# Four column strips for the first pass's projection, and the experts' TensorE program written out

## The chip, the cores and the metric

The kernel runs on one core of a Trainium2 chip. The core has a matrix engine (TensorE, PE in the profile; PEld is its weight load), VectorE (DVE), ScalarE (ACT), GpSimd (POOL), and SyncE (SP), which here only issues DMAs. The metric is the device time of one launch in microseconds; lower is better.

## The reference

The model is a state-space mixer followed by a mixture of experts, each between layer norms, with residuals. The shapes are B, L, D = 4, 2048, 512, S = 16 states, 16 experts of width 2048 and 512 tokens each.

```
def mixer(x):
    xn = layernorm(x) * ln_g + ln_b
    x_proj, z = split(xn @ W_in.T + b_in);  z = silu(z)
    dt = clip(exp(log_dt), 1e-4, 1)
    B_proj = x_proj @ W_B.T * dt.mean()              # (B, L, S)
    A_mean = exp(t * log_A).mean(over D)             # one decay curve per state
    x_mean = causal_conv(B_proj, A_mean)             # along L, per state
    y = (x_mean @ W_C.T + D_skip * x_proj) * z
    return y @ W_out.T + b_out + x

def ffn(x):
    xn = rmsnorm(x) * norm_weight
    probs = softmax(xn @ router_weight.T + router_bias)
    idx = top_k(logits.T, 512)                       # each expert takes its 512 best tokens
    y = gelu(xn[idx] @ fc1.T + fc1_bias) @ fc2.T + fc2_bias
    return scatter_add(y * gates) / scatter_add(gates)

x = x + layernorm(mixer(layernorm(x)))
x = x + layernorm(ffn(layernorm(x)))
```

## The kernel before

It runs in stages, each a block of five programs, one per engine, that meet in semaphores: `prepare` (weights, decay curves, first pass over x, convolution), `mixer` (second pass), `choose` (the experts' tokens) and `experts`. The order on each engine is the order in which its program is written. Loops go through the helper `peeled(eng, count, body)`: it writes the first and the last turn out and puts the turns between into a loop of the engine (`Fori`), in which counts that a wait needs come from registers.

**The first pass** in `prepare` takes x in 16 groups of 512 tokens (GROUPS), four groups to a batch, with `peeled` over the four batches: batches 1 and 2, groups 4 to 11, are the loop. For each group VectorE takes statistics (`stats`), GpSimd makes mean and scale from them (`normalise`, L417 to L425) and centres half of the group (`centre`, L431); ScalarE centres the other half (L330). TensorE turns the centred tiles (`turn`, L611, 16 transposes), ScalarE copies them from the banks to `at` (L340), and SP writes `at` to DRAM as `x_turned` (L286) and loads x for the group four ahead (L255). TensorE then projects: four matmuls (L620) with the weights `wbxt`, 16 columns each, over the four parts of D, adding up in 16 partitions of bank 6 or 7. Here `wbxt` is W_B and W_in joined. VectorE adds the bias and reverses the tokens into `bp` (L533, 16 partitions), TensorE turns `bp` with four small transposes (L629), and VectorE copies them into `xtok` (L537), which the convolution reads. On TensorE the order for group g is: projection of g, turning of g+1, turning of bp of g.

Around the pass stand TensorE's preparations (L581, L590: small matmuls in fp32) and, behind it, the turning of the mixer's weights and the convolution, for which SP loads `raw` (the Toeplitz rows) from the last batch on.

**The experts.** All engines' programs run over PAIRS = 8 pairs of experts with `peeled`: pair 0, a loop of six turns, pair 7. An expert has 16 steps f. TensorE does `up` (12 matmuls), for f > 0 `down` of the step before (12 matmuls), and at f = 1 and 2 the list of the next expert's tokens (`make_list`, L1353, 16 matmuls, and `fold_list`, L1360). All of `up` and `down` go through the helper `three` (L1325): every product is three fp32r matmuls of split operands.

Of the kernel before, what the change touches and what calls it, by code (L numbers as in the profile page):

```python
# [27 lines left out]
ALU = mybir.AluOpType  # L28
ACT = mybir.ActivationFunctionType
AX_X = mybir.AxisListType.X  # L30

P = 128
B, L, D = 4, 2048, 512
S = 16
# [3 lines left out]
GT = 4  # L38
GROUP = GT * P
GROUPS = N // GROUP  # L40
DT = D // P
# [13 lines left out]
BLK = 32  # L55
# [34 lines left out]
def peeled(eng, count, body):  # L90

    body(0)
    with eng.Fori(1, count - 1) as i:
        body(i)
    body(count - 1)
# [86 lines left out]
def prepare(nc, c, xf, A_log, W_B, W_C, D_skip, log_dt, W_in, b_in, W_out, b_out, ln_g, ln_b,  # L182
# [3 lines left out]
    with ExitStack() as ctx:  # L186
        sb = lambda name, shape, dt=F32: ctx.enter_context(nc.sbuf_tensor(name, shape, dt))
# [6 lines left out]
        g_col, b_row = sb("g_col", [P, DT]), sb("b_row", [P, D])  # L194
# [3 lines left out]
        step_q, step_r = sb("step_q", [P, DQ]), sb("step_r", [P, DR])  # L198
        dt_sum = sb("dt_sum", [P, 1])
        zero_pad = sb("zero_pad", [S, PAD])  # L200
        wbt, wbx, wbxt = sb("wbt", [P, DT, S]), sb("wbx", [S, D]), sb("wbxt", [P, DT, S])
        bias_b = sb("bias_b", [S, 1])
        six = sb("six", [P, 2, GT, 6])
        mv = sb("mv", [P, 2, GT, 2])
        small = sb("small", [P, 2, 6, GT])
        bp = sb("bp", [S, 2, GROUP])
        xtok = sb("xtok", [P, S, 2 * LT, B])
        xs = sb("xs", [P, 2, 2, LT, 2, B], F32R)
        cv = sb("cv", [64, 2, CHUNK])
        at = c.at_in  # L210
# [26 lines left out]
        PARTS = 4  # L237
        parts = [slice(i * TOEP // PARTS, (i + 1) * TOEP // PARTS) for i in range(PARTS)]
        HALF = GT // 2
        CONSTS = 8  # L240

        jobs = []
        for h in range(2):
# [148 lines left out]
        def _(pool):  # L392
            own = Chain(pool, pool_own, consts)
# [4 lines left out]
            pool.memset(c.minus_half[:], -0.5).then_inc(consts, 1)  # L398
            pool.memset(c.router_b[:], 0.0).then_inc(consts, 1)
            pool.memset(zero_pad[:], 0.0).then_inc(consts, 1)  # L400
            pool.memset(xtok[:], 0.0).then_inc(consts, 1)
            pool.iota(step_q[:], [[DR, DQ]], base=0, channel_multiplier=0,
                      allow_small_or_imprecise_dtypes=True).then_inc(consts, 1)
# [56 lines left out]
        def _(dve):  # L460
            own = Chain(dve, dve_own, consts)
# [21 lines left out]
            for o, st, n in ((pe_, step_q, DQ), (qe, step_r, DR)):  # L483
                dve.tensor_tensor(o[:], ea[:].unsqueeze(2).to_broadcast([P, DT * S, n]),
                                  st[:].unsqueeze(1).to_broadcast([P, DT * S, n]), ALU.mult).then_inc(decay_in, 1)
            dve.wait_ge(wb_done, 1)
            dve.tensor_copy(wbt[:].rearrange("p t s -> p (t s)"), c.bank[4][:, 0:DT * S]).then_inc(wb_ready, 1)

# [11 lines left out]
            stats(0, 1)  # L500
            dve.wait_ge(wbx_done, 1)
            dve.tensor_copy(wbx[:], c.bank[5][0:S, :]).then_inc(wbx_ready, 1)
            dve.tensor_copy(bias_b[:], c.bank[4][0:S, 256:257]).then_inc(wbx_ready, 1)
            dve.wait_ge(wbx_done, 2)
            for i in range(DT):
                dve.tensor_scalar(wbxt[:, i], c.bank[4][:, i * S:(i + 1) * S], g_col[:, i:i + 1], None, ALU.mult
                                  ).then_inc(wbx_ready, 1)
            dve.wait_ge(amean_done, 1)
            for h in range(2):
# [14 lines left out]
            def batch(b):  # L524
                for g in range(GT):
                    group, slot = b * GT + g, g % 2
                    if not (isinstance(b, int) and b == B - 1 and g >= GT - 2):
                        stats(*((b, g + 2) if g < GT - 2 else (b + 1, g + 2 - GT)))
                    elif g == GT - 2:
                        late_weights()  # L530
                    dve.wait_ge(proj_done, group + 1)
                    need(dve, ptok_done, group - 1)
                    dve.tensor_scalar(backwards(bp[:, slot].rearrange("s (t k) -> s t k", t=GT)),  # L533
                                      c.bank[6 + slot][0:S, :].rearrange("s (t k) -> s t k", t=GT), bias_b[:, 0:1],
                                      None, ALU.add).then_inc(proj_ready, 1)
                    dve.wait_ge(ptok_done, group + 1)
                    dve.tensor_copy(xtok[:, :, LT + GT * g:LT + GT * g + GT, b],  # L537
                                    c.bank[4 + slot][:, 0:GT * S].rearrange("p (t s) -> p s t", t=GT)
                                    ).then_inc(ptok_ready, 1)
# [9 lines left out]
            for n, (_, scale, head, tail) in enumerate(jobs):  # L549
                dve.wait_ge(w_head, n + 1)  # L550
                if scale is None:
                    ins = dve.tensor_tensor(tail, c.bank[n % 4][:], f32(head), ALU.subtract)
                else:
                    ins = dve.scalar_tensor_tensor(tail, c.bank[n % 4][:], scale, f32(head), ALU.mult, ALU.subtract)
# [19 lines left out]
        def _(pe):  # L574
            pe.wait_ge(consts, CONSTS)
            pe.wait_ge(loaded, LOADS)
            for i in range(DT):
                ins = pe.transpose(c.bank[4][:, i * S:(i + 1) * S], wbn[:, i * P:(i + 1) * P], c.ident[0:S, 0:S])
# [9 lines left out]
            for s in range(S):  # L588
                for d in range(DT):
                    ins = pe.matmul(c.bank[6 + s // 8][0:DQ, (s % 8) * DR:(s % 8 + 1) * DR], pe_[:, d * S + s], qe[:, d * S + s],  # L590
                                    start=(d == 0), stop=(d == DT - 1))
            ins.then_inc(amean_done, 1)
            pe.wait_ge(biased, DT)
            for i in range(DT):
                ins = pe.matmul(c.bank[4][0:S, 256:257], wbt[:, i], c.bias_in[:, i:i + 1], start=(i == 0), stop=(i == DT - 1))
            ins.then_inc(wbx_done, 1)
            pe.wait_ge(wbx_ready, 2)
            for i in range(DT):
                ins = pe.transpose(c.bank[4][:, i * S:(i + 1) * S], wbx[:, i * P:(i + 1) * P], c.ident[0:S, 0:S])
# [14 lines left out]
            def batch(b):  # L614
                for g in range(GT):
                    group, slot = b * GT + g, g % 2
                    pe.wait_ge(at_ready, GT * (group + 1))
                    need(pe, proj_ready, group - 1)
                    for d in range(DT):
                        ins = pe.matmul(c.bank[6 + slot][0:S, :], wbxt[:, d], at[:, slot, d], start=(d == 0), stop=(d == DT - 1))  # L620
                    ins.then_inc(proj_done, 1)
                    if g < GT - 1:
                        turn(b, g + 1)
                    elif not isinstance(b, int) or b < B - 1:
                        turn(b + 1, 0)
                    need(pe, proj_ready, group + 1, consts)
                    need(pe, ptok_ready, group - 1, consts)
                    for t in range(GT):
                        ins = pe.transpose(c.bank[4 + slot][:, t * S:(t + 1) * S], bp[:, slot, t * P:(t + 1) * P],  # L629
                                           c.ident[0:S, 0:S])  # L630
                    ins.then_inc(ptok_done, 1)
            turn(0, 0)
            pe.wait_ge(wbx_ready, 2 + DT)
# [5 lines left out]
            for n, (sources, _, _, _) in enumerate(jobs):  # L639
                need(pe, w_tail, n - 3)  # L640
                for i, src in enumerate(sources):
                    ins = pe.transpose(c.bank[n % 4][:, i * P:(i + 1) * P], src, c.ident[:])
# [598 lines left out]
def experts(nc, c, fc1_weight, fc2_weight, fc2_bias, of):  # L1241
    with ExitStack() as ctx:
# [51 lines left out]
        PAIRS = E // 2  # L1294
# [26 lines left out]
        def _(pe):  # L1321
# [43 lines left out]
            def pair(i):  # L1365
                for j in range(2):
                    e = 2 * i + j
                    for f in range(FT):
                        up(e, j, f)
                        if not final(e):  # L1370
                            if f == LIST_AT:
                                make_list(e + 1)
                            if f == LIST_AT + 1:
                                fold_list(e + 1)
                        if f > 0:
                            down(e, f - 1)
                    down(e, FT - 1)
            peeled(pe, PAIRS, pair)

        @block.scalar  # L1380
        def _(act):
# [374 lines left out]
```

## Time and profile before

| | |
|---|---|
| median of 3 runs | 2460.13 us (2459.79 to 2461.14) |
| the profiled execution | 2459.34 us, its span 2457.6 us |
| PE busy | 2238.7 us, 91% of the span |
| PEld busy | 1785.8 us, 73% |
| DVE busy | 1718.1 us, 70% |
| ACT busy | 997.5 us, 41% |
| POOL busy | 1069.5 us, 44% |
| DMA, mean over the span | 157 GB/s |

The span is the time from the first to the last instruction of the profiled execution. Busy shares are means over stages that differ: in the experts PE is busy all the time, in the stage that chooses tokens hardly at all, and in the first pass PE, DVE, POOL and the DMA engines are all busy for most of it. So each stage has to be read by itself, by the waits in it.

### The profile page before, as it was taken

How to read it: one execution, taken by the hardware profiler on the slowest of the kernel's cores; microseconds unless marked ns; L12 is line 12 of the kernel's file. 1: busy time of each engine (PE TensorE's matmuls, PEld its weight loads, DVE VectorE, ACT ScalarE, POOL GpSimd, SP SyncE). 2: the span in 40 equal slices, each digit the busy share in tenths (PEclk: the TensorE clock that was granted, in tenths of full speed). 3: DMA queues.
4: the chain of work that ended last, by engine and by line, in shares of the span. 5: the costliest groups of instructions: out<-in, count | busy, mean ns of one | idle time of the engine just before them, and what ended most of it. 6: DMA issues, size and time to landing. Idle time of an engine off the chain costs nothing.

```text
span 2457.6 us, 34837 instructions
## 1 busy us (share of the span) xinstructions
PE 2238.7 (91%) x10455; PEld 1785.8 (73%) x10455; DVE 1718.1 (70%) x3184; ACT 997.5 (41%) x1669; POOL 1069.5 (44%) x1263
## 2 busy tenths in 40 slices
PE   7988999999999720499999999999999999999996
PEld 3477777777777610388888888888888888888885
DVE  6674565656556478577788788778777778778775
ACT  4563232232333200244445454455455444545442
POOL 5712455454645430335346335435534534543523
PEclk9999999999999955699999999999999999999998
DMA  8975454544543110877779768868778777976870
GB/s 288 330 253 197 157 179 159 179 160 160 174 145 142 68 46 13 146 124 166 155 141 188 152 137 173 173 131 171 161 165 150 162 161 140 186 154 136 172 156 34
DMA packets 380354, 386.04 MB, mean 157 GB/s; under 512 B 34576, under 2 KB 300832, under 8 KB 374080
## 3 DMA queue, kind: packets, MB, share of 16 engines
q1 hardware_dynamic: 349904, 298.53, 52.6%
q0 software_dynamic: 27328, 84.41, 11.5%
q8 instruction: 88, 1.44, 0.3%
q10 hardware_dynamic: 2992, 1.32, 0.2%
q14 instruction: 42, 0.34, 0.1%
HBM read 265.04 MB, written 119.13 MB: 156 GB/s over the span
## 4 chain that ended last, share of the span: by engine, by line
PE 57%; DVE 1%; issue 1%; POOL 1%; DMA 0%; ACT 0%; POOLq 0%; DVEq 0%
PE bank L1325 57%; PE bank L1353 1%; POOL e_xe L1640 1%; POOL out_dram L1688 0%; DVE e_both L1522 0%; DVE e_six L1548 0%; DMA e_xe<-xn,e_idx_part 0%; DVE e_hot_hi L1471 0%; DVE e_xet L1465 0%; DVE e_xt L1460 0%; DVE e_done L1557 0%; DVE e_done L1554 0%; ACT e_xet L1406 0%; DVE e_hot_tok L1478 0%; DVE e_fold L1561 0%
## 5 line engine op out<-in xcount | busy, mean ns | idle before, releaser
L1325 PE MATMUL bank<-e_xet,e_w 128*128 128x512 f32 x3072 | 737.4, 390 | 38.3 <-DVE e_xet L1465 34.4
L1325 PE MATMUL bank<-e_w,e_hr 128*128 128x512 f32 x3072 | 738.7, 390 | 0.0
L1325 PEld LDWEIGHTS bank<-e_xet,e_w 128*128 128x128 f32 x3072 | 577.2, 188 | 160.3 <-issue 40.5
L1325 PEld LDWEIGHTS bank<-e_w,e_hr 128*128 128x128 f32 x3072 | 574.6, 188 | 118.2
L1393 ACT ACTIVATE e_h<-bank,b 128x512 f32<-128x512 f32 x256 | 176.5, 689 | 713.6 <-issue 492.9
L1454 DVE TENSOR_TENSOR e_hr<-e_h,e_hr 128x512 fp32r<-128x512 f32 x256 | 177.6, 694 | 307.9 <-ACT e_hr L1395 307.5
L775 PE MATMUL bank<-m_xt,w_in 128*128 128x512 f32 x1536 | 373.8, 399 | 6.1 <-DVE m_xt L958 6.1
L1640 POOL DMA_INDIRECT e_xe<-xn,e_idx_part x256 | 299.9, 1171 | 156.3 <-issue 128.4
L775 PEld LDWEIGHTS bank<-m_xt,w_in 128*128 128x128 f32 x1536 | 288.0, 189 | 74.2 <-DVE m_xt L958 6.3
L1659 POOL DMA_INDIRECT rows<-e_both,e_idx_acc x60 | 60.3, 1006 | 351.6 <-DVE e_both L1522 338.6
L1386 ACT CAST e_w<-e_w1t 128x512 fp32r<-128x512 f32 x256 | 158.2, 618 | 120.6 <-DVE e_w2t L1441 120.5
L775 PE MATMUL bank<-w_out,m_yr 128*128 128x512 f32 x768 | 189.5, 403 | 2.3 <-DVE m_yr L1014 2.2
L1437 DVE STREAM_TRANSPOSE e_w1t<-e_w1n 128x512 uint32<-128x512 uint32 x256 | 180.2, 704 | 5.4 <-DMA e_w2n<-in_L_ffn_fc_weight_dram 5.4
L1447 DVE TENSOR_TENSOR e_w<-e_w1t,e_w 128x512 fp32r<-128x512 f32 x256 | 175.4, 685 | 1.8
L1449 DVE TENSOR_TENSOR e_w<-e_w2t,e_w 128x512 fp32r<-128x512 f32 x256 | 175.5, 686 | 0.0
L775 PEld LDWEIGHTS bank<-w_out,m_yr 128*128 128x128 f32 x768 | 143.3, 190 | 43.8 <-DVE m_yr L1014 10.5
L1441 DVE STREAM_TRANSPOSE e_w2t<-e_w2n 128x512 uint32<-128x512 uint32 x256 | 171.4, 669 | 0.0
L1395 ACT CAST e_hr<-e_h 128x512 fp32r<-128x512 f32 x256 | 158.9, 621 | 8.2
L1387 ACT CAST e_w<-e_w2t 128x512 fp32r<-128x512 f32 x256 | 157.9, 617 | 0.0
L864 ACT ACTIVATE m_v<-m_v,m_small 128x512 f32<-128x512 f32 x64 | 47.0, 804 | 239.7 <-POOL m_small L914 239.7
L1696 POOL TENSOR_TENSOR e_done<-e_done,e_both 128x512 f32<-128x512 f32 x60 | 77.4, 1291 | 139.9 <-ACT e_done L1401 139.8
L911 POOL TENSOR_SCALAR m_small<-m_mv 128x4 f32<-128x4 f32 x16 | 3.2, 198 | 264.3 <-DVE m_mv L1036 264.3
(247 smaller groups left out, 2486.1 us busy)
## 6 DMA issues: line engine op xcount, KB each, us to landing
e_w1n<-in_L_ffn_fc_weight_dram SPq DMA_DIRECT2D x256, 256.0 KB, 7.2
e_w2n<-in_L_ffn_fc_weight_dram SPq DMA_DIRECT2D x256, 256.0 KB, 8.1
raw<-decay SPq DMA_DIRECT2D x16, 1088.0 KB, 5.6
rows<-m_zero SPq DMA_DIRECT2D x16, 1056.0 KB, 5.4
xg<-in_L_attn_x_dram SPq DMA_DIRECT2D x16, 1024.0 KB, 7.2
x_turned<-at_in SPq DMA_DIRECT2D x16, 1024.0 KB, 4.9
at_in<-x_turned SPq DMA_DIRECT2D x16, 1024.0 KB, 5.4
m_xg<-in_L_attn_x_dram SPq DMA_DIRECT2D x16, 1024.0 KB, 7.5
```

Source lines behind the costliest of these rows:

```text
L775: ins = pe.matmul(bank, w, m, start=first_mm and n == 0, stop=last_mm and n == len(ops) - 1)
L1325: ins = pe.matmul(bank, w, m, start=first_mm and n == 0, stop=last_mm and n == len(ops) - 1)
L1386: act.copy(w1[0][:, f % 4], w1t[:, f % 2]).then_inc(w1_head, 1)
L1387: act.copy(w2[0][:, f % 4], w2t[:, f % 2]).then_inc(w2_head, 1)
L1393: act.activation(h[:, f % 2], c.bank[4 + f % 2][:], ACT.Gelu, bias=c.b1[:, e, f:f + 1]).then_inc(h_ready, 1)
L1395: act.copy(hr[0][:, f % 2], h[:, f % 2]).then_inc(h_head, 1)
L1437: dve.transpose(blocks_turned(w1t[:, f % 2]).bitcast(U32), w1n[:, q % 2].rearrange("p (i k) d -> p k i d", k=Q)[:, k].rearrange("p i (c a) ...
L1441: dve.transpose(w2t[:, f % 2].rearrange("p (n b) -> p n b", b=BLK).bitcast(U32), w2n[:, q % 2, :, k * BLK:(k + 1) * BLK].bitcast(U32)).the ...
L1447: dve.tensor_tensor(w1[1][:, f % 4], w1t[:, f % 2], f32(w1[0][:, f % 4]), ALU.subtract).then_inc(w1_tail, 1)
L1449: dve.tensor_tensor(w2[1][:, f % 4], w2t[:, f % 2], f32(w2[0][:, f % 4]), ALU.subtract).then_inc(w2_tail, 1)
L1454: dve.tensor_tensor(hr[1][:, f % 2], h[:, f % 2], f32(hr[0][:, f % 2]), ALU.subtract).then_inc(h_tail, 1)
L1640: pool.indirect_dma_start(out=xe[:, n], out_offset=None, in_=xn_parts, in_offset=at, bounds_check=DT * N - 1).then_inc(xe_in, 16)
```

## The change

Two edits, which touch different stages.

In the first pass each of the four projection matmuls writes a strip of its own: 32 columns (the 16 of `wbxt` and 16 of zeros), partitions 32 d to 32 d + 31 of the bank, with nothing added up between them. VectorE's bias add then covers 128 partitions (`bias_b` is zero outside the first 16). The small transposes become matmuls against `fold_b`, a matrix of zeros and ones that sums the four strips while it turns them. `fold_b` is made once by VectorE from the identity; GpSimd zeroes `wbxt` and `bias_b` ahead of `xtok`.

In the experts TensorE's program no longer goes through `peeled`: all 8 pairs are written out. The other engines' programs stay as they are.

```diff
-        wbt, wbx, wbxt = sb("wbt", [P, DT, S]), sb("wbx", [S, D]), sb("wbxt", [P, DT, S])
-        bias_b = sb("bias_b", [S, 1])
+        wbt, wbx, wbxt = sb("wbt", [P, DT, S]), sb("wbx", [S, D]), sb("wbxt", [P, DT, BLK])
+        bias_b = sb("bias_b", [P, 1])
+        fold_b = sb("fold_b", [P, S])
...
-        bp = sb("bp", [S, 2, GROUP])
+        bp = sb("bp", [P, 2, GROUP])
...
+            pool.memset(wbxt[:], 0.0).then_inc(consts, 1)
+            pool.memset(bias_b[:], 0.0).then_inc(consts, 1)
             pool.memset(xtok[:], 0.0).then_inc(consts, 1)
...
+            own.then(dve.tensor_reduce(fold_b[:], c.ident[:].rearrange("p (d k) -> p k d", d=DT)[:, 0:S], AX_X, ALU.add))
             dve.wait_ge(wb_done, 1)
...
                     dve.tensor_scalar(backwards(bp[:, slot].rearrange("s (t k) -> s t k", t=GT)),
-                                      c.bank[6 + slot][0:S, :].rearrange("s (t k) -> s t k", t=GT), bias_b[:, 0:1],
+                                      c.bank[6 + slot][:].rearrange("s (t k) -> s t k", t=GT), bias_b[:, 0:1],
                                       None, ALU.add).then_inc(proj_ready, 1)
...
                     for d in range(DT):
-                        ins = pe.matmul(c.bank[6 + slot][0:S, :], wbxt[:, d], at[:, slot, d], start=(d == 0), stop=(d == DT - 1))
+                        ins = pe.matmul(c.bank[6 + slot][BLK * d:BLK * (d + 1), :], wbxt[:, d], at[:, slot, d], start=True, stop=True)
...
                     for t in range(GT):
-                        ins = pe.transpose(c.bank[4 + slot][:, t * S:(t + 1) * S], bp[:, slot, t * P:(t + 1) * P],
-                                           c.ident[0:S, 0:S])
+                        ins = pe.matmul(c.bank[4 + slot][:, t * S:(t + 1) * S], bp[:, slot, t * P:(t + 1) * P], fold_b[:],
+                                        start=True, stop=True)
...
-            peeled(pe, PAIRS, pair)
+            for i in range(PAIRS):
+                pair(i)
```

On TensorE, the first groups of the first pass, before (the sizes are those of the output; the line numbers of the changed kernel lie 4 higher from here on):

```order
L590 MATMUL bank<-qe,pe_ 32x64 x64
L595 MATMUL bank<-bias_in,wbt 16x1 x4
L599 MATMUL bank<-ident,wbx 128x16 x4
L611 MATMUL bank<-ident,cen 128x128 x16
L620 MATMUL bank<-at_in,wbxt 16x512 x4
L611 MATMUL bank<-ident,cen 128x128 x16
L629 MATMUL bank<-ident,bp 128x16 x4
```

The same place in the changed kernel:

```order
L594 MATMUL bank<-qe,pe_ 32x64 x64
L599 MATMUL bank<-bias_in,wbt 16x1 x4
L603 MATMUL bank<-ident,wbx 128x16 x4
L615 MATMUL bank<-ident,cen 128x128 x16
L624 MATMUL bank<-at_in,wbxt 32x512 x4
L615 MATMUL bank<-ident,cen 128x128 x16
L633 MATMUL bank<-fold_b,bp 128x16 x4
```

Nothing moves: the four projections write 32 partitions each in place of 16, and the four matmuls on bp read fold_b in place of the identity.

On TensorE, the end of pair 0 and the start of the loop over pairs, before (REGISTER_ALU and ISA rows work out the counts for waits):

```order
L1325 MATMUL bank<-e_w,e_hr 128x512 x24
L93 UNCONDITIONAL_BRANCH
L93 ISA
L71 REGISTER_ALU
L1333 ISA
L1325 MATMUL bank<-e_xet,e_w 128x512 x12
L1330 REGISTER_ALU
L1325 MATMUL bank<-e_xet,e_w 128x512 x12
L1350 REGISTER_ALU
L71 REGISTER_ALU
L1353 MATMUL bank<-e_hot_tok,e_hot_hi 128x128 x16
```

The same place in the changed kernel, from pair 0 to pair 1:

```order
L1329 MATMUL bank<-e_w,e_hr 128x512 x24
L1329 MATMUL bank<-e_xet,e_w 128x512 x24
L1357 MATMUL bank<-e_hot_tok,e_hot_hi 128x128 x16
L1329 MATMUL bank<-e_w,e_hr 128x512 x12
L1329 MATMUL bank<-e_xet,e_w 128x512 x12
L1364 MATMUL bank<-e_blocks_out,e_fold 128x32
```

The branch and the register work are gone, and so is the jump back at the loop's end; the matmuls keep their order.

## Rows read from the trace of the kernel before

**Rows 1.** The page's chain that ended last, shares of the span by line.
```profile
PE bank L1325 57%; PE bank L1353 1%; POOL e_xe L1640 1%; POOL out_dram L1688 0%; DVE e_both L1522 0%; DVE e_six L1548 0%; DMA e_xe<-xn,e_idx_part 0%; DVE e_hot_hi L1471 0%; DVE e_xet L1465 0%; DVE e_xt L1460 0%; DVE e_done L1557 0%; DVE e_done L1554 0%; ACT e_xet L1406 0%; DVE e_hot_tok L1478 0%; DVE e_fold L1561 0%
```

**Rows 2.** The chain in order of time, experts: start us, length us, what.
```profile
1028.34 0.91 PE bank L1353 x16
...
1116.52 0.91 PE bank L1353 x16
...
1375.64 0.74 issue
...
2268.35 0.91 PE bank L1353 x16
```

**Rows 3.** Waits of PE, 1100 to 2436 us: waiter, releaser, total, times, longest.
```profile
PE bank L1325 <- issue: 3.9, 5, 0.9
```

**Rows 4.** Timeline, one cycle: start, length, instruction [idle before <-releaser].
```profile
85.49 0.19 POOL L417 TENSOR_SCALAR small<-mv 128x4 f32<-128x4 f32 x1 [0.65 <-DVE mv L472]
...
85.71 1.73 PEld L611 LDWEIGHTS bank<-ident,cen 128*128 128x128 f32 x16 [0.85 <-issue]
85.71 1.97 PE L611 MATMUL bank<-ident,cen 128*128 128x128 f32 x16
...
85.91 0.74 DVE L533 TENSOR_SCALAR bp<-bank,bias_b 16x512 f32<-16x512 f32 x1 [0.72 <-PE bank L620]
86.53 2.05 ACT L340 COPY at_in<-bank 128x512 f32<-128x512 f32 x4 [3.08 <-PE bank L611]
...
87.61 0.42 PE L629 MATMUL bank<-ident,bp 16*128 16x16 f32 x4
...
88.17 0.27 DVE L537 COPY xtok<-bank 128x64 f32 x1 [1.53 <-PE bank L629]
88.36 2.47 DVE L469 BATCH_NORM_STATS2 six<-xg 128x6 f32<-128x512 f32 x4
...
88.64 3.61 PE L620 MATMUL bank<-at_in,wbxt 128*16 128x512 f32 x8 [0.61 <-ACT at_in L340]
...
89.58 1.52 POOL L431 TENSOR_SCALAR cen<-xg,small 128x512 f32<-128x512 f32 x2 [0.32 <-POOL inv_std L425]
...
91.47 0.19 POOL L417 TENSOR_SCALAR small<-mv 128x4 f32<-128x4 f32 x1 [0.37 <-issue]
...
92.18 1.97 PE L611 MATMUL bank<-ident,cen 128*128 128x128 f32 x16
92.28 0.74 DVE L533 TENSOR_SCALAR bp<-bank,bias_b 16x512 f32<-16x512 f32 x1 [0.96 <-PE bank L620]
```

**Rows 5.** SP's timeline in the first pass, issues of x_turned.
```profile
30.83 0.36 SPq L286 DMA_DIRECT2D x_turned<-at_in  x1
...
56.40 0.36 SPq L286 DMA_DIRECT2D x_turned<-at_in  x1
...
107.88 0.34 SPq L286 DMA_DIRECT2D x_turned<-at_in  x1
...
126.89 0.33 SPq L286 DMA_DIRECT2D x_turned<-at_in  x1
```

**Rows 6.** GpSimd's timeline, first groups, ahead of the loop.
```profile
28.83 0.19 POOL L417 TENSOR_SCALAR small<-mv 128x4 f32<-128x4 f32 x1
...
33.89 0.19 POOL L417 TENSOR_SCALAR small<-mv 128x4 f32<-128x4 f32 x1
```

**Rows 7.** Waits of all engines, 25 to 150 us, GpSimd's own pauses.
```profile
POOL small L417 <- issue: 2.0, 4, 0.6
```

**Rows 8.** TensorE's timeline, small fp32 matmuls ahead of the first pass.
```profile
12.78 0.59 PE L581 MATMUL bank<-dtc,ones 128*128 128x4 f32 x2
...
19.36 7.33 PE L590 MATMUL bank<-qe,pe_ 128*32 128x64 f32 x128
```

**Rows 9.** Stretches: length, busy us of PE, PEld, DVE, ACT, POOL, clock, DMA, GB/s.
```profile
30.00:56.00 26.00, 23.42 (x113) 10.99 (x112) 14.96 (x41) 14.53 (x26) 19.85 (x40) 1.00 0.93 318
56.00:108.00 52.00, 46.90 (x225) 22.06 (x226) 30.83 (x82) 28.05 (x50) 35.45 (x71) 1.00 0.95 325
```

More of the change, by code:

```diff
@@ L239, in prepare @@
         HALF = GT // 2
-        CONSTS = 8
+        CONSTS = 10
         jobs = []
@@ L502, in _ @@
             dve.tensor_copy(wbx[:], c.bank[5][0:S, :]).then_inc(wbx_ready, 1)
-            dve.tensor_copy(bias_b[:], c.bank[4][0:S, 256:257]).then_inc(wbx_ready, 1)
+            dve.tensor_copy(bias_b[0:S, :], c.bank[4][0:S, 256:257]).then_inc(wbx_ready, 1)
             dve.wait_ge(wbx_done, 2)
             for i in range(DT):
-                dve.tensor_scalar(wbxt[:, i], c.bank[4][:, i * S:(i + 1) * S], g_col[:, i:i + 1], None, ALU.mult
+                dve.tensor_scalar(wbxt[:, i, 0:S], c.bank[4][:, i * S:(i + 1) * S], g_col[:, i:i + 1], None, ALU.mult
                                   ).then_inc(wbx_ready, 1)
```

## The prediction

> **What bounds the kernel now.** I read the chain of waits first. It puts 57% of the span on one line, the experts' matmul helper [rows 1]: there TensorE runs without a gap except where its own program turns. In the chain in order of time the list matmuls L1353 come once per expert and so mark the expert's period: 1028.34 to 1116.52 is 88.18 us, with no gap. From the first to the last of them there are 14 periods in 1240.01 us [rows 2], and 14 x 88.18 is 1234.5, so 5.5 us are lost somewhere (5.4 with the digit that rounding hides: most of the undisturbed periods read 88.19). TensorE's waits name the place: five waits "issue", 3.9 us in all [rows 3], the first of them at 1375.64, between expert 3 and expert 4 [rows 2], that is, at the first jump back of the loop over pairs (first pair and last pair stand outside it, six turns, five jumps back). The rest of the 5.4 us is the slower restart behind each jump. Nothing else shows in that stage, so what is won there goes to the end.
>
> The other place is the first pass. SP's issues of x_turned mark its beat: 30.83 to 126.89, 15 intervals, 96.06 us, 6.4 us each [rows 5]. Followed through one cycle [rows 4], the beat is a ring of TensorE and ScalarE: projection of group g from 88.64, turning of group g+1 from 92.18 (3.54 later), ScalarE's first copy 0.82 after the turning starts (85.71 to 86.53), four copies 2.05, next projection 0.06 after the last. 3.54 + 0.82 + 2.05 + 0.06 = 6.47, which is the distance of the two turnings (85.71 to 92.18).
>
> **Part 1: the experts written out.** Five jumps back go; the matmuls, their order and all other engines' programs stay. The straight parts that exist today (first pair, entry into the loop, last pair) run at the same 88.18 us period, so a longer straight program has no cost that the trace shows. Who is late next: VectorE and ScalarE keep their loops and their own jumps. VectorE jumps after its last add of the expert, and the hidden tail it owes next is wanted only after two groups of 12 matmuls and the list, over 6 us later (an expert has 32 such groups in 88.18 us, 2.7 each, and the list takes 0.91 [rows 2]); ScalarE has as long. A jump of the kind TensorE shows, 1.1 us (5.4 / 5), hides there. Worth: **-5.4 us**, with the bounds 0 (the stall comes back elsewhere) and -5.5.
>
> **Part 2: the projection in four strips.** Today four matmuls add into the same 16 columns. Each is two records of TensorE, 8 records in 3.61 us, about 0.43 each [rows 4]. The change gives each matmul its own 32 columns and its own partitions of the bank. No row of this trace shows matmuls on different columns side by side, so the cost is bounded: 8 places x 0.43 = 3.54 if they go one after another as now, 2 places (0.95 with a tail of 0.1) if all four strips run together. I take 5 places, 2.25 us: TensorE starts its matmuls in order, the two records of one matmul use the same columns and follow each other, but the second of one strip can run beside the first of the next. That is -1.29 on the ring. The Trainium skill ("TensorE: Matmul & The Clock Gate", Packing small matmuls) reports 2.38 times for three column strips; an estimate by it would be some 1.5 us here and, as the next paragraph shows, would leave the sum nearly as it is.
>
> With that the ring needs 6.47 - 1.29 = 5.18, and other rings come up. The folding first: four transposes of 16 partitions, 0.42 us [rows 4], become four full fp32 matmuls against fold_b, each of two records as the projection's are. By the weight loads of the turning, 16 in less than 1.97 us, 0.11 to 0.12 each [rows 4], 8 records are about 1.0 us. The bounds are the small matmuls L590 (128 in 7.33 us, 8 x 0.057 = 0.46) and the cold L581 (0.59 for 2, so 2.4) [rows 8]; I take 1.0, since the weights have the turning's shape. VectorE's bias add goes from 16 to 128 partitions with the same 512 elements each: I take its 0.74 as it is. Now each ring per group:
> - TensorE alone: 2.25 + 1.97 + 1.0, with the hand-overs some 0.2: 5.4.
> - VectorE with TensorE: from the copy to xtok (88.17) to the end of the statistics (92.28 - 0.96 idle = 91.32) 3.15, bias add 0.74, fold 1.0, hand-overs 0.05, 0.1 and 0.14: 5.2.
> - GpSimd: outside the loop the normalisation starts at 28.83 and 33.89, 5.06 apart with no wait [rows 6]. Inside the loop over batches (groups 5 to 12, eight intervals) the waits against registers cost more: 85.49 to 91.47 is 5.98, with 0.37 "issue" [rows 4]; the four such pauses have a mean of 0.5 [rows 7], so 6.1.
> - the DMA engines: 2.10 MB per group. At 325 GB/s they are 0.95 busy [rows 9]; if a share of 1 were the limit, 342 GB/s would allow 6.1 per group. The loads of x run about two groups ahead, so over a few groups a lag of under 3 us is not waited for.
>
> So the new beat is 6.1 in the eight loop intervals (GpSimd, with the DMA just beside it) and 5.4 in the first four (TensorE); for the last three, where the DMA also brings the Toeplitz rows, I take 5.6. 4 x 5.4 + 8 x 6.1 + 3 x 5.6 = 87.2, against 96.06: **-8.9**. At the end of the pass the last projection and the last fold stand bare: -1.29 + 0.6 = **-0.7**. At the start VectorE makes fold_b before it reads wbt; GpSimd zeroes two small tiles before xtok, and nothing waits for that: TensorE's second piece of work starts at 12.78 [rows 8], once the weights are there, and the memsets are the first thing that GpSimd does. I take **+0.3** for the reduction, between 0 and 0.5, since VectorE runs nearly without a gap to the first statistics. What follows the pass (weight turning, Toeplitz loads, convolution) starts from its last steps and moves with it.
>
> A rule speaks against this part. Before the turning TensorE's weight load sits idle for 0.85 us and starts only as the last projection matmul is over [rows 4], so the change between the two kinds of work already waits today, with about 0.1 us of bare time. The Trainium skill ("TensorEngine Tiling (Array Packing)", Key Properties) says that a change of tiling mode drains the engine. If that came new, twice per group, at the bare 0.1 seen, the bare intervals would lose 7 x 0.2 = 1.4 us; I leave it out, since a turning to 16 columns and back has the same shape of wait now.
>
> **Sum.** -5.4 - 8.9 - 0.7 + 0.3 = -14.7. The profiled execution took 2459.34 (span 2457.6, 1.7 around it); 2444.6 after. The median of the runs is 0.8 above the profiled one: **2445.4**.
>
> **Rivals.**
> 1. The strips don't run side by side: the second part doesn't do what it says. For it: no row shows such overlap, and these are fp32 matmuls of two records. Then the ring stays at 6.47; the fold of 1.0 just fits under the copies (fold starts 87.61, copies end 86.53 + 2.05 = 88.58). Only the last fold and the head cost, 0.9: 2460.1 - 5.4 + 0.9 = 2455.6. Chance 20%.
> 2. The DMA engines become the bound in the whole pass, at 6.1 per group: 15 x 6.1 = 91.5, so -4.6 in place of -8.9: 2449.7. For it: the share of 0.95 now; against it: x is loaded ahead, and the writes of x_turned, half of the traffic, have no reader in the pass. Chance 15%.
> 3. The written-out program pays for its length: code comes from memory and each pair is fetched anew. Then part 1 gives nothing: 2450.8. Against it: the straight pairs of today. Chance 5%.
> 4. Slower: the fold is dear and the strips are serial. TensorE alone then needs 3.54 + 1.90 (turning to fold) + fold + 0.1 and becomes the bound once the fold passes about 0.95 us; at the upper price, 2.4, it needs 7.9, 15 x 1.5 = +22 us: 2460 - 5 + 22 = 2477. It decides from 1.3 us per fold on (5.4 / 15 = 0.36 more than 0.95). For it: the cold L581; against it: TensorE ran that one as its second piece of work, and the turning's loads of the same shape take 0.11. Chance 5%.
>
> **How the numbers follow.** The forecast has 55%, its own range 2441 (strips all together, later beat 5.2 and 6.0) to 2449. With rival 2 and 3 that is 75% up to 2451; rival 1 has to come in to reach 8 in 10, so the range is 2441 to 2456. A measurement of this kernel can tell 0.2%, 4.9 us, from no change. Faster by more: forecast, rivals 2 and 3, and a third of rival 1, which lies on that line (2455.2): 0.81. Within: the rest of rival 1 and the milder part of rival 4: 0.14. Slower: 0.05.
>
> **What would show it.** In the experts: no "issue" wait of TensorE, 14 list periods in 1234.6 us. In the first pass: a projection of about 2.25 us up to the start of the turning (3.54 would be rival 1, 0.95 all strips together), folds of about 1.0, x_turned issues 5.4 apart at first and 6.1 in the loop, GpSimd's normalisation without waits for VectorE there. The granted clock of the pass must stay at 1.00; at a lower one the turning's 1.97 grows and the beat with it. I would be wrong if x's loads land later than about 10 us, or if the stages behind the pass did not start some 9 us earlier.

## The result and the profile after

| | before | changed |
|---|---|---|
| median, us (lowest to highest, 4 runs each on one chip) | 2460.64 (2459.79 to 2461.64) | 2437.76 (2436.43 to 2439.01) |
| ratio, 95% interval | | 0.9907 (0.989 to 0.9924) |
| profiled execution, its span | 2459.34, 2457.6 | 2437.76, 2436.0 |

The change takes 22.9 us off, 0.93%. The forecast was to take 14.7 us off; the time lies 3.2 us under the low end of the range. The spans of the two profiled executions differ by 21.6 us. Where they went, from mark to mark in the two traces ("said" is the prediction's change):

| stretch | mark | before | after | change | said |
|---|---|---|---|---|---|
| head | first x_turned issue | 30.83 | 31.69 | +0.86 | +0.3 |
| first pass | 15 intervals of these issues | 96.06 | 81.56 | -14.50 | -8.9 |
| its end | last projection to the weight turning | 4.79 | 2.85 | -1.94 | -0.7 |
| between | weight turning to the experts' first list | 896.63 | 895.97 | -0.66 | 0 |
| experts | 14 list periods | 1240.01 | 1234.61 | -5.40 | -5.4 |
| rest | after the last list | 189.25 | 189.24 | 0 | 0 |

The page of the changed kernel, its span, engines and chain by line (compare [rows 1]):

```profile
span 2436.0 us, 34692 instructions
...
PE   2217.3 (91%) x10519; PEld 1790.3 (73%) x10519; DVE 1716.0 (70%) x3185; ACT 1001.9 (41%) x1669; POOL 1069.4 (44%) x1265
...
PE bank L1329 57%; PE bank L1357 1%; POOL e_xe L1645 0%; POOL out_dram L1693 0%; DVE e_both L1527 0%; DVE e_six L1553 0%; DMA e_xe<-xn,e_idx_part 0%; DVE e_hot_hi L1476 0%; DVE e_xet L1470 0%; DVE e_xt L1465 0%; DVE e_done L1562 0%; DVE e_done L1559 0%; ACT e_xet L1411 0%; DVE e_hot_tok L1483 0%; DVE e_fold L1566 0%
```

The same helper of the experts' matmuls still holds 57% of the chain; it is the waits around it that went. The chain in order of time, changed kernel, list matmuls (first, second, last; compare [rows 2]):

```profile
1012.15 0.91 PE bank L1357 x16
1100.33 0.91 PE bank L1357 x16
...
2246.76 0.91 PE bank L1357 x16
```

The undisturbed period is 88.18 us as before, and now all fourteen have it: 2246.76 - 1012.15 = 1234.61. TensorE's waits from 1100 to 2420 us, five "issue" before [rows 3], are none.

The first pass, SP's issues of x_turned in the changed kernel: the first, those at the two ends of the loop over batches, and the last (compare [rows 5]):

```profile
31.69 0.36 SPq L287 DMA_DIRECT2D x_turned<-at_in  x1
...
51.15 0.36 SPq L287 DMA_DIRECT2D x_turned<-at_in  x1
...
97.01 0.34 SPq L287 DMA_DIRECT2D x_turned<-at_in  x1
...
113.25 0.33 SPq L287 DMA_DIRECT2D x_turned<-at_in  x1
```

Four intervals ahead of the loop take 19.46 us (4.87 each, said 5.4), eight in it 45.86 (5.73, said 6.1), three behind it 16.24 (5.41, said 5.6).

One cycle in that loop, the timeline of the changed kernel (compare [rows 4]; start, length, instruction, idle time before it and its releaser):

```profile
60.58 0.19 POOL L420 TENSOR_SCALAR small<-mv 128x4 f32<-128x4 f32 x1
...
61.63 1.01 POOL L425 TENSOR_TENSOR small<-small,minus_half 128x4 f32<-128x4 f32 x1
62.01 1.06 PE L624 MATMUL bank<-at_in,wbxt 128*32 128x512 f32 x8
62.78 0.20 POOL L426 TENSOR_TENSOR small<-small 128x4 f32<-128x4 f32 x1
62.93 1.01 POOL L427 TENSOR_TENSOR small<-small,minus_half 128x4 f32<-128x4 f32 x1
63.06 1.52 ACT L331 ACTIVATE cen<-xg,small 128x512 f32<-128x512 f32 x2 [1.16 <-POOL small L426]
64.01 1.36 PE L615 MATMUL bank<-ident,cen 128*128 128x128 f32 x8 [0.93 <-ACT cen L331]
64.67 1.52 POOL L434 TENSOR_SCALAR cen<-xg,small 128x512 f32<-128x512 f32 x2 [0.32 <-PE bank L615]
65.40 0.72 DVE L537 TENSOR_SCALAR bp<-bank,bias_b 128x512 f32<-128x512 f32 x1
65.57 1.41 PE L615 MATMUL bank<-ident,cen 128*128 128x128 f32 x8 [0.21 <-POOL cen L434]
66.28 0.19 POOL L420 TENSOR_SCALAR small<-mv 128x4 f32<-128x4 f32 x1
66.81 0.96 PE L633 MATMUL bank<-fold_b,bp 128*128 128x16 f32 x8
67.71 1.06 PE L624 MATMUL bank<-at_in,wbxt 128*32 128x512 f32 x8
```

Read it by engine. **TensorE:** the projection takes 1.06 us, two places of 0.43 with a tail: all four strips run at once. The fold takes 0.96. TensorE now waits for ScalarE (0.93) and for GpSimd (0.21), where ScalarE waited for TensorE before. **GpSimd:** its normalisation starts at 60.58 and 66.28, 5.70 apart, with no wait for VectorE at its head (0.65 before, [rows 4]). By these rows GpSimd sets the beat in the loop: ScalarE waits 1.16 for its L426, and TensorE for both. The run with GpSimd's loop written out, below, puts this to the test.

Stretches of the first pass in the changed kernel (columns as in [rows 9]); the two short ones lie in one slow interval, 73.47 to 80.10:

```profile
30.00:51.00 21.00, 17.68 (x137) 11.86 (x134) 15.37 (x41) 16.14 (x28) 18.52 (x37) 1.00 0.91 335
51.00:97.00 46.00, 37.66 (x257) 24.57 (x256) 29.62 (x80) 30.36 (x48) 35.14 (x73) 0.93 1.01 384
...
74.00:76.00 2.00, 0.95 (x12) 0.42 (x4) 1.77 (x3) 1.40 (x2) 1.38 (x4) 1.00 1.07 429
...
78.00:80.00 2.00, 2.00 (x12) 1.95 (x11) 0.00 (x0) 1.17 (x2) 1.47 (x4) 0.50 1.01 390
```

The DMA share goes past 1 and the rate to 384 GB/s, beyond the 342 that I had taken as where a share of 1 would lie. The granted clock has a dip to 0.50, that is 1.2 of 2.4 GHz, behind a stretch in which TensorE was busy for 0.95 of 2 us; that one interval takes 6.63 us. Such a wait alone does not bring the dip: from 68 to 70 us and from 92 to 94 us TensorE was busy for 0.90 of 2 us, and the clock stayed at 1.00 in those stretches and in the ones right behind them.

### The profile page after: what moved, and what is told of

The parts are those of the page before. It is cut to its first block, busy times and chain, and to the rows that moved or that the text cites. A ratio compares the mean times of both kernels' runs of the same rounds, so it can differ in the third digit from the quotient of the medians.

```text
span 2436.0 us, 34692 instructions
## 1 busy us (share of the span) xinstructions
PE 2217.3 (91%) x10519; PEld 1790.3 (73%) x10519; DVE 1716.0 (70%) x3185; ACT 1001.9 (41%) x1669; POOL 1069.4 (44%) x1265
## 4 chain that ended last, share of the span: by engine, by line
PE 58%; DVE 1%; POOL 1%; issue 1%; DMA 0%; ACT 0%; POOLq 0%; DVEq 0%
PE bank L1329 57%; PE bank L1357 1%; POOL e_xe L1645 0%; POOL out_dram L1693 0%; DVE e_both L1527 0%; DVE e_six L1553 0%; DMA e_xe<-xn,e_idx_part 0%; DVE e_hot_hi L1476 0%; DVE e_xet L1470 0%; DVE e_xt L1465 0%; DVE e_done L1562 0%; DVE e_done L1559 0%; ACT e_xet L1411 0%; DVE e_hot_tok L1483 0%; DVE e_fold L1566 0%
```

## The experiments

**Each edit alone.** The questions were whether the two add up and whether the experts' gain is the jumps.

```diff
 # strips_only, against the changed kernel
-            for i in range(PAIRS):
-                pair(i)
+            peeled(pe, PAIRS, pair)
 # unroll_only, against the kernel before
-            peeled(pe, PAIRS, pair)
+            for i in range(PAIRS):
+                pair(i)
```

> The four strips alone; the experts keep their loop on TensorE. Theory: the two edits add up, and the first pass carries the larger part. By the two profiles the steps from the start to the end of the pass are 15.5 us shorter and the jumps back in the experts worth 5.4 us, so 2460.6 - 15.5 - 0.7 = 2444.4 us, with five issue waits of TensorE in the experts as before (3.9 us). Rival: the written-out program gives more than its waits show (code of the experts lies elsewhere), then this run keeps clearly less than two thirds of the 22.9 us, above 2448 us.

> TensorE's program for the experts written out alone; the first pass as before. Theory: the five jumps back go and nothing else changes, -5.4 us, 2455.2 us, 14 list periods in 1234.6 us, x_turned still 6.4 us apart. Rival: as for the strips alone, some 2452 us or less, if code placement carries a part.

strips_only: 2443.33 us, ratio 0.9928 (0.9914 to 0.9941). unroll_only: 2454.66 us, ratio 0.997 (0.9959 to 0.9981). Against the kernel before on that chip (2462.22) that is -18.9 and -7.6. The product of the ratios, 0.9898, lies inside the interval of both together, so within what these runs can tell the edits add. The median of unroll_only lies some 2 us under what the 5.4 of its list periods gives; its seven runs spread over 5.3 us. Waits of TensorE in the experts, strips_only, 1100 to 2420 us:

```profile
PE bank L1329 <- issue: 4.8, 5, 1.3
```

The five waits are there with the loop and gone without it, whatever the first pass does; with unroll_only the fourteen periods are 1032.80 to 2267.41, 1234.61 us again. Its x_turned issues run from 31.57 to 127.63, 96.06 as before. The Trainium skill ("Runtime: NRT & Kernel Launch", Instruction fetch mechanics) says that a taken branch breaks the sequential prefetch of code and can stall the engine; the five waits at five jumps agree with it, though no row here shows the fetch itself.

**How long the projection may be.** Theory A: in the changed kernel GpSimd's sets (a set is its instructions for one group) hold the beat, so the projection has slack. Theory B: TensorE's ring holds it, so each 0.85 us is paid fifteen times. Two strips, and one:

```diff
 # two_strips (one_strip has 1 for 2 and 32 for 64)
-  pe.matmul(c.bank[6 + slot][BLK * d:BLK * (d + 1), :], ..., start=True, stop=True)
+  pe.matmul(c.bank[6 + slot][BLK * (d % 2):BLK * (d % 2 + 1), :], ..., start=(d < 2), stop=(d >= DT - 2))
-  dve.tensor_scalar(backwards(bp[:, slot]...
+  dve.tensor_scalar(backwards(bp[0:64, slot]...
-  pe.matmul(..., bp[:, slot, t * P:(t + 1) * P], fold_b[:],
+  pe.matmul(..., bp[0:64, slot, t * P:(t + 1) * P], fold_b[0:64, :],
```

> As the changed kernel, but the four projections share two strips (parts 0 and 2 of D add up in one, 1 and 3 in the other), and bias, fold and bp cover 64 partitions. If strips run side by side only as far as their columns differ, the projection takes four places of 0.43, about 1.9 us. Theory A: GpSimd sets the beat of the pass (5.05 us outside its loop, 5.70 inside), and the projection has slack: x_turned keeps the distances of the changed kernel, only the last projection costs 0.9, 2438.6 us. Theory B: the shorter projection itself is what made the pass short, all 0.9 us of it per group: 15 x 0.9 = 13 us more, 2451 us.

> As the changed kernel, but all four projections add up in one strip of 32 columns, and bias, fold and bp cover 32 partitions: the strips are gone, the rest of the change (fold as matmuls, the experts written out) stays. Theory: without different columns nothing runs side by side, the projection is back at 3.5 us, the ring of TensorE and ScalarE at 6.4 us, and only the 5.4 us of the experts are left, less some 0.5 for the last fold: 2456 us. Rival: the gain of the pass comes from the fold or from not adding up, then x_turned comes faster than 6.3 us and the time is below 2452 us.

The projection in TensorE's timeline, two_strips and then one_strip:

```profile
32.50 1.91 PE L624 MATMUL bank<-at_in,wbxt 128*32 128x512 f32 x8 [0.93 <-ACT at_in L341]
```

```profile
31.60 3.59 PE L624 MATMUL bank<-at_in,wbxt 128*32 128x512 f32 x8 [0.92 <-ACT at_in L341]
```

two_strips: 2439.01 us, ratio 0.9908 (0.9892 to 0.9923); its fifteen intervals take 81.58 us against 81.56. Between 1.06 and 1.91 us the projection's length is hidden in the beat: A holds, B falls. one_strip: 2454.37 us, ratio 0.9976 (0.9967 to 0.9985), intervals 96.89 in all, 6.46 each. With 32 columns shared by all four matmuls nothing runs side by side and the ring is back where the prediction had it (6.47): rival 1's price for no overlap, 2455.6, was right within 1.3 us. A projection of 3.6 us is paid for, one of 1.9 is not; 2.25 was not run. On one strip the four matmuls also add up in the same place, so this run does not tell shared columns from adding up as the reason that they follow one another.

**GpSimd's loop.** If GpSimd's set of 5.70 us is the beat, writing its loop over batches out brings it to the 5.04 us that it has outside.

```diff
 # pool_out, against the changed kernel
-            peeled(pool, B, batch)
+            for b in range(B):
+                batch(b)
```

> As the changed kernel, with GpSimd's program of the first pass written out too (no loop over batches, waits against constants). Theory A: GpSimd sets the beat, so groups 5 to 12 fall from 5.70 to about 5.05 us: 8 x 0.6 and half a microsecond of the jump back, -5 us, 2432.5 us. Theory B: the DMA engines set it in the loop (their share there is 1.01 at 384 GB/s, 2.10 MB in 5.46 us): at most -2 us, 2436 us, and VectorE's statistics wait for x.

2435.01 us, ratio 0.9889 (0.9874 to 0.9904); 31.96 to 109.15, 77.19 us, so 4.4 less than the changed kernel, and undisturbed intervals read 5.05 and 5.07 (56.60, 61.65, 66.72). The edit touches GpSimd's program alone, so its share in the beat is shown. The mean interval is 5.15: the granted clock has a dip here too (0.56 from 74 to 76 us, 0.58 from 76 to 78), and the next waits come up (two rows of the waits of all engines, pool_out, 30 to 112 us):

```profile
ACT at_in L341 <- DMA x_turned<-at_in: 4.8, 7, 1.2
POOL small L420 <- DVE mv L476: 2.9, 7, 0.6
```

ScalarE waits for a write of x_turned to land, to have its buffer back, and GpSimd waits for VectorE again.

**Two powers in one.** The normalisation's two powers are 1.01 us each; joined into one instruction of twice the width the set should shrink, unless another ring stands just behind.

```diff
 # pool_pow, beside the edit of pool_out
-                own.then(pool.tensor_tensor(sm(3), sm(1), c.minus_half[:], ALU.pow))
-                pool.tensor_tensor(sm(4), sm(0), sm(3), ALU.mult).then_inc(normal, 1)
-                own.then(pool.tensor_tensor(sm(5), sm(2), c.minus_half[:], ALU.pow))
+                own.then(pool.tensor_tensor(small[:, slot, 3:5, :], small[:, slot, 1:3, :], ..., ALU.pow))
+                pool.tensor_tensor(sm(5), sm(0), sm(3), ALU.mult).then_inc(normal, 1)
 # pow_half_x, beside both
-                        load_x(b + 1, g)
+                        sp.dma_start(xg[:, g, 0:HALF], xv[(b + 1) * GT + g][:, 0:HALF]).then_inc(x_in[g], 16)
```

> As the kernel with GpSimd's first pass written out, and in normalise the two powers of 4 columns become one of 8. If the power's 1.0 us is a fixed price, GpSimd needs about 4.0 us per group in place of 5.05. Theory A (GpSimd still sets the beat): the beat falls to 4.6 or so, where VectorE and TensorE stand, -6 us against that kernel, 2429 us. Theory B (the DMA engines set it now, busy at 410 GB/s): the beat cannot fall under 2.10 MB / 0.415 = 5.05 us for groups that also load x, at most -1.5 us, 2433.5 us, and ScalarE's copies wait longer for x_turned to leave.

> As the kernel with the two powers joined, but from batch 1 on only half of each group's x is loaded (the other half keeps the tokens of batch 0, so that later values are those of other tokens): 1.57 MB per group in place of 2.10. If the DMA engines set the beat there, it falls towards 4.5 us in groups 5 to 11 and ScalarE no longer waits for x_turned; if an engine sets it, the beat stays as with the whole x.

pool_pow: 2434.84 us, ratio 0.989 (0.9875 to 0.9906), the same as pool_out; intervals 80.10 us in all, with one of 7.65 (62.23 to 69.88). pow_half_x, a single run: 2434.65 us, and the same pattern (60.83 to 68.48 is 7.65 again) at a DMA share of 0.83. So the traffic of x does not make that interval. The timeline of pool_pow around it:

```profile
58.42 0.28 DVE L542 COPY xtok<-bank 128x64 f32 x1 [2.73 <-PE bank L634]
...
61.65 0.19 POOL L420 TENSOR_SCALAR small<-mv 128x4 f32<-128x4 f32 x1 [2.00 <-DVE mv L476]
...
62.49 1.64 POOL L425 TENSOR_TENSOR small<-small,minus_half 128x8 f32<-128x8 f32 x1
...
64.20 0.20 POOL L427 TENSOR_TENSOR small<-small 128x4 f32<-128x4 f32 x1
...
64.49 1.52 ACT L331 ACTIVATE cen<-xg,small 128x512 f32<-128x512 f32 x2 [2.42 <-issue]
...
65.43 3.67 PE L616 MATMUL bank<-ident,cen 128*128 128x128 f32 x16 [1.09 <-ACT cen L331]
```

ScalarE's pause of 2.42 us is marked "issue", and in the expectations of the runs that follow I took it for the jump of ScalarE's loop. The rows say otherwise: it ends 0.09 us after GpSimd's multiplication L427 (64.20 + 0.20), for which the centring waits. GpSimd had waited 2.00 us for VectorE's statistics, and VectorE 2.73 for a fold that came late. Four stretches of the same kernel, two around 54 us and two around 66, show how it came to be late and what followed:

```profile
52.00:54.00 2.00, 0.89 (x10) 0.23 (x3) 1.90 (x4) 1.17 (x2) 1.81 (x5) 1.00 0.98 392
54.00:56.00 2.00, 2.00 (x11) 1.75 (x10) 1.59 (x6) 1.31 (x3) 0.96 (x5) 0.53 1.08 428
...
64.00:66.00 2.00, 0.91 (x7) 0.58 (x4) 2.00 (x4) 1.51 (x2) 1.81 (x5) 0.59 1.07 416
66.00:68.00 2.00, 2.00 (x11) 2.00 (x10) 1.27 (x6) 1.16 (x3) 1.07 (x5) 0.50 1.00 417
```

TensorE stands waiting (0.89 us busy of 2), its granted clock falls to 0.53, and the turning at 53.78 takes 3.52 us, so that the fold behind it comes late. The waits that follow from it are the rows above. Then TensorE is busy for 0.91 of 2 us, and the clock is down again, at 0.59 and then 0.50: the turning at 65.43 takes 3.67 us where the one at 47.92 took 2.23. That the first dip made the work behind it late is in these rows. That the wait brought the second dip is not shown, only that the two stand together: from 82 to 84 us TensorE was busy for 0.91 of 2 us again, and the clock stayed at 1.00.

**All loops of the first pass written out.**

```diff
 # all_out: in the first pass of sp, act, pool, dve and pe, against the changed kernel
-            peeled(<engine>, B, batch)
+            for b in range(B):
+                batch(b)
```

> As the kernel with GpSimd's first pass written out, and the other four engines' programs of the first pass written out too. Theory A: GpSimd's 5.05 us per group stays the beat; ScalarE's pauses at its jumps (0.8 and 1.6 us) and TensorE's stretch at half clock that follow from its idle time mostly go: x_turned 5.05 to 5.3 apart throughout, 15 intervals in 77 us, about 2434 us, equal to the kernel with GpSimd alone within 2 us. Theory B: the DMA engines stand at 410 to 420 GB/s, the same figure.

> The same with the two powers joined, GpSimd at about 4.6 us per group. What held the kernel with the joined power back was ScalarE's jump (2.4 us without a releaser at 62 us) and half clock of TensorE behind it, if theory A holds; without loops x_turned then comes 4.7 to 4.9 us apart, 15 intervals in some 72 us, -5 us against all written out, 2429 us. Theory B: with 2.10 MB per group at 415 GB/s nothing under 5.05 us can last over the first twelve groups, so no more than -1 us.

all_out: 2431.8 us, ratio 0.9883 (0.9867 to 0.99), 29.0 us under the kernel before on that chip, where pool_out is 27.2 under it on its chip. Its x_turned intervals are 75.59 us in all; from 51.20 to 101.55 each is 5.02 to 5.06. Stretch 51 to 90 us of all_out:

```profile
51.00:90.00 39.00, 34.00 (x248) 21.21 (x247) 29.66 (x80) 27.28 (x47) 34.54 (x69) 1.00 1.03 415
```

The clock reads 1.00. The intervals are 1.6 us shorter than those of pool_out, and the times differ by 1.8 us, with intervals of the two ratios that overlap almost wholly; so a gain over pool_out is not shown, and the loops were not tried apart. all_out_pow, all_out with the joined power, gives 2431.73 us (0.9881, 0.9864 to 0.9897): nothing more. It has a ScalarE pause of 2.14 us like the one above (at 63.98) with no loop left, so the theory of ScalarE's jump falls. Its steady intervals are 5.03 us (92.78, 97.83, 102.85), and GpSimd waits for VectorE in each of them (0.5 us), so something at 5.0 other than GpSimd's set must hold the beat there: the DMA engines at 417 GB/s (82 to 103 us), or another ring.

**DMA or a ring at 5.0 us.** Both kernels with half of x's loads left out, a single run each:

```diff
 # all_out_half_x, all_out_pow_half_x
-                        load_x(b + 1, g)
+                        sp.dma_start(xg[:, g, 0:HALF], xv[(b + 1) * GT + g][:, 0:HALF]).then_inc(x_in[g], 16)
```

> All five programs of the first pass written out, powers apart, and from batch 1 on half of each group's x is left out of the loads (the other half keeps older tokens): 1.57 MB per group in place of 2.10 while groups 0 to 11 are written. Theory A (GpSimd alone holds the beat at 5.05): x_turned stays 5.05 apart, and what changes is only the DMA share, near 0.8. Theory B (the DMA engines alone hold it): the beat falls to 4.6 to 4.7 us.

> The same with the two powers joined, so GpSimd needs some 4.6 us. If the DMA engines were what kept the full-x kernel at 5.04 us once GpSimd was lighter, the beat now falls to about 4.6 us, as far as TensorE's clock stays at full speed; if it stays at 5.0, neither of the two was the bound.

all_out_half_x: 2433.07 us, intervals 5.04 to 5.06 at 313 GB/s: with a quarter of the traffic gone the beat is the same, so GpSimd's set is enough to hold it. all_out_pow_half_x: 2431.13 us, intervals 4.85 and 5.02 in turn, 4.94 in the mean, where about 4.6 was expected if the DMA engines alone had held the beat. One cycle of that kernel in the timeline (the last row is cut off by the end of the window):

```profile
75.42 2.46 DVE L475 BATCH_NORM_STATS2 six<-xg 128x6 f32<-128x512 f32 x4
...
76.36 1.52 ACT L332 ACTIVATE cen<-xg,small 128x512 f32<-128x512 f32 x2 [1.19 <-issue]
...
77.22 2.24 PE L619 MATMUL bank<-ident,cen 128*128 128x128 f32 x16 [0.94 <-ACT cen L332]
...
78.39 0.19 POOL L422 TENSOR_SCALAR small<-mv 128x4 f32<-128x4 f32 x1 [0.36 <-DVE mv L478]
...
79.30 0.96 PE L637 MATMUL bank<-fold_b,bp 128*128 128x16 f32 x8
...
80.30 0.27 DVE L544 COPY xtok<-bank 128x64 f32<-128x64 f32 x1 [1.36 <-PE bank L637]
80.44 0.68 DVE L475 BATCH_NORM_STATS2 six<-xg 128x6 f32<-128x512 f32 x1
```

Here a ring runs through two groups. From ScalarE's centring (76.36) over the turning, the fold and the copy to xtok to the next statistics (80.44) is 4.08 us; from statistics to GpSimd's L422 (75.42 to 78.39) 2.97; from L422 to the centring 2.83 (0.83 to the power, 1.72 to the multiplication, 0.28 to ScalarE). That is 9.88 us for two groups, 4.94 each, which is the beat. The joined power, 1.64 in place of 1.01, lies on this ring: it shortens GpSimd's set and makes the ring longer by 0.63 per two groups, so by these rows joining can gain no more than the 0.1 us per interval from 5.04 to 4.94.

With all of x the steady beat is 5.03, and rows of all_out_pow speak to the last 0.09 us. Two loads of x, and the statistics that read them:

```profile
83.10 0.43 SPq L256 DMA_DIRECT2D xg<-in_L_attn_x_dram  x1
88.12 0.43 SPq L256 DMA_DIRECT2D xg<-in_L_attn_x_dram  x1
...
93.17 2.47 DVE L475 BATCH_NORM_STATS2 six<-xg 128x6 f32<-128x512 f32 x4
...
98.21 2.47 DVE L475 BATCH_NORM_STATS2 six<-xg 128x6 f32<-128x512 f32 x4
```

Each of the two loads lands 10.1 us after its issue, at 93.2 and 98.2, just as its statistics start. From the copy to xtok to the start of the statistics is 0.32 us there and 0.14 with half of x, whose loads land after 6.0 to 6.4 us, over 3 us ahead. That is 0.18 per two groups, the 0.09. So by these rows, with the powers joined, the loads of x hold the statistics back: the prediction's own sign of being wrong, loads that land later than about 10 us, comes up here as the next limit.

## Why the prediction was right and wrong

**Right.** The two places that bound the kernel, and the experts to the hundredth: 14 x 88.18, no wait left, -5.40. VectorE's and ScalarE's own jumps hide, as argued. The ring of TensorE and ScalarE breaks, and in the loop GpSimd sets the beat without waiting for VectorE. The fold costs 0.96 (said 1.0), VectorE's bias add 0.72 (said 0.74).

**Wrong: the term of the beat, -8.9, measured -14.5.** Its three parts missed on the same side:
- *Eight intervals at 6.1, measured 5.73 (2.9 us of the miss).* This is the step that cost most: I counted GpSimd's "issue" pauses, 0.37 in the cycle shown and 0.5 in the mean [rows 4, 7], as a price of its loop. Its work between two starts was 5.98 - 0.37 = 5.61 in the same rows, and its normalisation waited 0.65 for VectorE one group earlier. As soon as GpSimd ran without waiting, the pauses were gone and the set was 5.70. They were idle time of an engine that had time.
- *First four at 5.4, measured 4.87 (2.1 us).* They read 3.88, 4.87, 5.04 and 5.67. The short first one makes up part of the late head: strips_only has its first issue 0.50 us earlier than the changed kernel and its second at the same time (35.58 and 35.57). My value came from TensorE alone with a projection of 2.25. It is 1.06, and with 1.97, 0.96 and the hand-overs TensorE needs some 4.2. So the mis-sized term is the projection: by its 2.25 TensorE's sum, 5.4, stood above GpSimd's 5.06 [rows 6] and became the bound. As measured it lies below, and by two_strips a projection of up to 1.91 does not bind either.
- *Last three at 5.6, measured 5.41 (0.6 us).* Here I had raised the value because the DMA also brings the Toeplitz rows; its share read 0.99 at 388 GB/s (97 to 113 us).

**Wrong: the end of the pass, -0.7, measured -1.94.** There the last projection stands bare, and there its true length does count: 2.5 us shorter instead of 1.3. **The head, +0.3, measured +0.86:** the reduction that makes fold_b takes 0.25 us; the rest is more than covered by one line of small matmuls ahead of the pass (L585, in the changed kernel L589), which took 5.17 us before, 6.12 in the changed kernel, 5.43 in strips_only and 5.93 in unroll_only, which has no fold_b at all. So it differs from kernel to kernel with and without the edit. The last 0.66 us, between pass and experts, are within what that stretch varies by where no edit touches it: it reads 895.99 us in strips_only, 900.35 in unroll_only and 895.12 in all_out.

**The rivals.** Rival 1 (no overlap) fell, as the projection's 1.06 us shows, with its price confirmed by one_strip within 1.3 us. Rival 2 (DMA as the bound at 6.1) fell: a share of 0.95 was no 95% of a limit, since 384 to 415 GB/s followed at shares of 1.01 to 1.03, and so the DMA engines did not stand just beside GpSimd in the loop either. Rivals 3 and 4 fell with the experts' periods and the fold's 0.96. For the rule on tiling modes that I had left out: in the cycle shown above the fold starts at 66.81, before the turning's modelled end (66.98), and the projection at 67.71, before the fold's (67.77). No price of the change of mode shows.

**The range.** Its low end, 2441, let all strips run together but kept beats of 5.2 and 6.0. With 5.6 for the last three intervals these give 2443.9, and 2442.6 if the end of the pass gains with a projection of 0.95, so 2441 is below the sum of what it names, and still not low enough. With the measured 4.9, 5.7, 5.4 and -1.9 the sum gives 2438.5. The projection's size and GpSimd's pauses each entered several of these terms on the same side, so the low end should have moved them together.

## What to carry to other kernels

When a ring is broken, the new beat is the longest chain of real work left. Time it on a stretch where its engine runs without waiting, and leave out pauses that an engine shows while it waits for others anyway. Make a step shorter only until the next limit: in the beat, a projection of 1.91 us did here what one of 1.06 did. A loop costs where its engine is the bound: 1.1 us per jump on TensorE in the experts, and on GpSimd up to 0.65 us in every group and not at the jump alone (5.70 in its loop and 5.05 written out). After each gain the question of who is late has to be asked again: here, with GpSimd's set made lighter, the loads of x held the beat at 5.03 and a ring through VectorE and GpSimd at 4.94, just under the 5.04 of the set. A pause marked "issue" has to be held against the end of each instruction that its engine could be waiting for.

## What the runs showed of the chip

- **Strips.** The same eight fp32 records with 32 columns each take 3.59 us on one strip, 1.91 on two and 1.06 on four: 1.9 and 3.4 times. I had thought that the two records of one matmul would follow each other and hold the next strip up for one of them; 1.06 us leaves no room for that. The Trainium skill ("TensorE: Matmul & The Clock Gate", Packing small matmuls) has 2.38 times for three strips, and these lie on either side of it.
- **DMA.** One core moved 410 to 415 GB/s through the first pass (pool_out 51 to 97 us, all_out 51 to 90 us), loads and writes together, where 325 looked nearly full before [rows 9]. A busy share near 1 said little about what was left. The Trainium skill ("DMA: Bandwidth & Descriptors", Where 436 GB/s comes from) puts the ceiling of the ports at 435 GB/s; these rates stay under it, while single stretches of 2 us read up to 443 (pool_out, 60 to 62 us).
- **GpSimd.** Its instructions for one group take 5.70 us in its loop, where the waits stand against registers, and some 5.05 outside it or written out. The difference lies between the small instructions: L420 to L422 is 0.36 us in the loop (60.58 to 60.94, changed kernel) and 0.28 outside it (44.21 to 44.49). A power over 128x4 takes 1.01 us and one over 128x8 takes 1.64.
- **TensorE's clock.** It fell to 0.50 of full (1.2 GHz) inside the pass after TensorE had stood waiting (0.95 us busy of 2, changed kernel), and at that clock the fold took 1.73 us and the projection 1.94. Where the clock falls behind a wait, TensorE's work is longer on top of it. It did not fall behind every such wait (0.90 of 2 us from 68 to 70, 1.00 behind it), and no run here shows what decides. In all_out, where TensorE was busy for 34.00 of 39 us, the clock read 1.00 from 51 to 90 us.
